# Linear attention and top-2 experts on one core: a running state for each batch's second half, bfloat16 bias rows, ids without repeated iotas, four dispatch buffers

## The diff under test

- Chunks 2 and 3 no longer take chunks 0 and 1 block by block. TensorE transposes the key features of chunks 0 and 1 (`k_rows`), a new `sum_state(n)` multiplies them with v and its column of ones, ScalarE copies the result (`to_state`), and `numerator(n, 1)` multiplies q of chunks 2 and 3 with it. The scores are four diagonal blocks and two off-diagonal ones. The q features get two buffers, since they are read one round later.
- The row constants (bias of v, shared bias, epsilon) were a float32r pair of high and low rows; they are now three bfloat16 terms at partitions 0, 32 and 64, all split by VectorE in `part_row`.
- The ids of the dispatched rows are float32, written by four iotas, one for each buffer; later batches add a constant on VectorE.
- The dispatch rows `ynb` have four buffers instead of three.

```diff
         wov = sb("wov", [P, D])
         wide = sb("wide", [P, 2, P])
 
-        bias_row, bias_hl = sb("bias_row", [LO + 1, 2, D]), sb("bias_hl", [LO + 1, 2, D], F32R)
-        eps_row, eps_hl = sb("eps_row", [LO + 1, 2, D + 1]), sb("eps_hl", [LO + 1, 2, D + 1], F32R)
-        pair_f, pair = sb("pair_f", [LO + 1, P]), sb("pair", [LO + 1, P], F32R)
+
+        sum_row, part_row = sb("sum_row", [LO + 1, N_ROW]), sb("part_row", [LO + 1, N_ROW], BF16)
+        rest_row = sb("rest_row", [LO + 1, N_ROW])
+        parts = sb("parts", [LO + 1, P], BF16)
         col = sb("col", [P, N_COL])
         row = sb("row", [P, D + NR])
         gate_sb = sb("gate_sb", [P, NR])
...
 
         arena = sb("arena", [P, 8 * TOK])
         xn = arena[:, 0:TOK].rearrange("p (c d) -> p c d", d=D)
-        xnT, q_exp, q_relu, qf, k_exp, k_relu, kf = [arena[:, i * TOK:(i + 1) * TOK] for i in range(1, 8)]
+
+        xnT, q_exp, q_relu, qf0, kf, k_relu, qf1 = [arena[:, i * TOK:(i + 1) * TOK] for i in range(1, 8)]
+        qf, k_exp = [qf0, qf1], kf
         back_low = [arena[:, 2 * i * TOK:2 * (i + 1) * TOK].rearrange("p (c k d) -> p c k d", k=TOP_K, d=D) for i in range(4)]
         v1 = [sb(f"v1_{i}", [P, CH, D + 1]) for i in range(2)]
         a_all = sb("a_all", [P, 10, P])
-        a_diag, a_off = a_all[:, 0:CH], a_all[:, CH:]
+
+
+        a_diag, a_pair, k_rows = a_all[:, 0:CH], a_all[:, CH:CH + 2], a_all[:, CH + 2:CH + 4]
+        state = a_all[:].rearrange("p k t -> p (k t)")[:, 2 * CH * P:2 * CH * P + D + 1]
         rden = sb("rden", [P, CH])
-        ynb_all = sb("ynb_all", [P, 3, TOP_K, CH, ROW])
-        ynb = [ynb_all[:, i] for i in range(3)]
+        ynb_all = sb("ynb_all", [P, YB, TOP_K, CH, ROW])
+        ynb = [ynb_all[:, i] for i in range(YB)]
 
 
         r_max, r_lg, r_ex = sb("r_max", [P, CH]), sb("r_lg", [P, CH, NR]), sb("r_ex", [P, CH, NR])
...
                 act_e.activation(seed[:, has], log_ve[:, has], ACT.Exp, scale=-0.5).then_inc(seed_done, 1)
 
             seed_of(0)
-            act_e.wait_ge(const_mm, 1)
-            act_e.activation(wov[:], bank[1][:, 0:D], ACT.Copy).then_inc(act_const, 1)
-            act_e.activation(bias_row[:], bank[1][0:LO + 1, D:3 * D].rearrange("p (k d) -> p k d", d=D), ACT.Copy).then_inc(act_const, 1)
-            act_e.wait_ge(dve_const, 2)
-            act_e.activation(bias_hl[:], bias_row[:], ACT.Copy)
-            act_e.activation(eps_hl[:], eps_row[:], ACT.Copy).then_inc(act_const, 1)
-            act_e.wait_ge(pool_const, 4)
-            act_e.activation(pair[:], pair_f[:], ACT.Copy).then_inc(act_const, 1)
+            def constants():
+                act_e.wait_ge(const_mm, 1)
+                act_e.activation(wov[:], bank[1][:, 0:D], ACT.Copy).then_inc(act_const, 1)
+                act_e.activation(sum_row[:, 0:2 * D], bank[1][0:LO + 1, D:3 * D], ACT.Copy).then_inc(act_const, 1)
 
             def norm1(n):
                 act_e.wait_ge(rstd_done, n + 1)
...
+                act_e.activation(state, bank[0][:, 0:D + 1], ACT.Copy).then_inc(state_ready, 1)
+
             def to_v1(n):
                 act_e.wait_ge(v_mm, n + 1)
                 if n > 1:
                     act_e.wait_ge(num_mm, 2 * (n - 1))
                 act_e.activation(v1[n % 2][:, :, 0:D], bank[3][:].rearrange("p (c d) -> p c d", d=D), ACT.Copy).then_inc(v_ready, 1)
 
-            def to_a_off(n):
-                act_e.wait_ge(off_mm, n + 1)
+            def to_pairs(n):
+
+                act_e.wait_ge(pair_mm, n + 1)
                 if n > 0:
                     act_e.wait_ge(num_mm, 2 * n)
-                act_e.activation(a_off[:, 0:4], bank[0][:].rearrange("p (k t) -> p k t", t=P), ACT.Copy).then_inc(off_ready, 1)
-                act_e.wait_ge(off2_mm, n + 1)
-                act_e.activation(a_off[:, 4:6], bank[2][:, 0:2 * P].rearrange("p (k t) -> p k t", t=P),
-                                 ACT.Copy).then_inc(off2_ready, 1)
+                    act_e.wait_ge(state_mm, n)
+                act_e.activation(a_all[:, CH:2 * CH], bank[0][:].rearrange("p (k t) -> p k t", t=P), ACT.Copy).then_inc(pair_ready, 1)
 
             def norm2(n):
-                b = n % 3
+                b = n % YB
                 act_e.wait_ge(rstd_done, n + 4)
-                if n >= 3:
-                    act_e.wait_ge(sent[b], sent_in(n - 3))
+                if n >= YB:
+                    act_e.wait_ge(sent[b], sent_in(n - YB))
                 for c in range(CH):
                     i = act_e.activation(ynb[b][:, 0, c, 0:D], acc[:, CH * n + c], ACT.Identity, bias=shift[:, 1, c:c + 1],
                                          scale=rstd[:, 1, c:c + 1])
...
 
+            constants()
             norm1(0)
             to_xnT(0)
             seed_of(1)
             for i in range(NB):
                 feature(i)
+                if i >= 1:
+                    to_state(i - 1)
...
                 if i + 1 < NB:
                     to_xnT(i + 1)
                 seed_of(i + 2)
-                to_a_off(i)
+                to_pairs(i)
                 if i >= 2:
                     route_exp(i - 2)
 
+            to_state(NB - 1)
             norm2(NB - 2)
             to_ynT(NB - 2)
             route_exp(NB - 2)
...
                 dve.scalar_tensor_tensor(shift[:, has], mv[:, has, :, 0], -1.0, rstd[:, has], ALU.mult, ALU.mult).then_inc(rstd_done, 1)
 
             def features(n):
-                if n > 0:
-                    dve.wait_ge(off2_mm, n)
                 dve.wait_ge(k_act, n + 1)
                 dve.scalar_tensor_tensor(kf, k_exp, 1.0, k_relu, ALU.min, ALU.add).then_inc(qk_ready, 1)
                 dve.wait_ge(q_act, n + 1)
-                dve.scalar_tensor_tensor(qf, q_exp, 1.0, q_relu, ALU.min, ALU.add).then_inc(qk_ready, 1)
+                if n > 1:
+                    dve.wait_ge(num_mm, 2 * (n - 1))
+                dve.scalar_tensor_tensor(qf[n % 2], q_exp, 1.0, q_relu, ALU.min, ALU.add).then_inc(qk_ready, 1)
 
             def diagonal(n):
                 dve.wait_ge(diag_mm, n + 1)
...
                 dve.wait_ge(place_step, 3 * n + 2)
                 dve.tensor_tensor(r_sel[:], onehot[:], r_pos[:].unsqueeze(1).to_broadcast([P, TOP_K, CH, NR]),
                                   ALU.mult).then_inc(place_step, 1)
-                if n >= 3:
-                    dve.wait_ge(sent[n % 3], sent_in(n - 3))
-                dve.reduce_sum(ynb[n % 3][:, :, :, D + 1], r_selw[:], AX_X)
+                if n >= YB:
+                    dve.wait_ge(sent[n % YB], sent_in(n - YB))
+                    dve.tensor_scalar(ynb[n % YB][:, :, :, D], ynb[n % YB][:, :, :, D], float(YB * TOP_K * TOK), None, ALU.add)
+                dve.reduce_sum(ynb[n % YB][:, :, :, D + 1], r_selw[:], AX_X)
                 dve.wait_ge(place_step, 3 * n + 3)
                 with nc.allow_low_precision(reason="whole numbers below 2**24"):
                     dve.reduce_sum(slot[:, n], r_sel[:], AX_X).then_inc(slot_ready, 1)
...
                     b2 = wt[i % NW][:, W_B2:W_BIAS].unsqueeze(1).to_broadcast([P, CH, D]) if kind == "t" else wq[i % 2][:, :, W_B2:W_BIAS]
                     if r >= NO:
                         dve.wait_ge(scattered[r % NO], scattered_in(r - NO))
-                    dve.tensor_copy(ids_of[:, r % 16], xg[r % 8][:, :, D].bitcast(U32))
+                    dve.tensor_copy(ids_of[:, r % 16], xg[r % 8][:, :, D])
                     dve.tensor_tensor(o_sb[r % NO][:], got, b2, ALU.add).then_inc(biased, 1)
...
             rsqrt(0)
 
             dve.wait_ge(pool_const, 4)
-            dve.memset(pair_f[0:1], 1.0)
-            dve.memset(pair_f[LO:], 1.0)
+            for k in (0, MI, LO):
+                dve.memset(parts[k:k + 1], 1.0)
             for g in range(2):
-                dve.memset(eps_row[:, g, D:], DEN_EPS)
-                dve.tensor_scalar(eps_row[:, g, 0:D], row[0:LO + 1, 0:D], DEN_EPS, None, ALU.mult)
+                e = R_EPS + g * (D + 1)
+                dve.memset(sum_row[:, e + D:e + D + 1], DEN_EPS)
+                dve.tensor_scalar(sum_row[:, e:e + D], row[0:LO + 1, 0:D], DEN_EPS, None, ALU.mult)
             dve.wait_ge(act_const, 2)
-            dve.tensor_tensor(bias_row[:, 0], bias_row[:, 0], row[0:LO + 1, 0:D], ALU.add).then_inc(dve_const, 1)
-            dve.wait_ge(dve_const, 2)
-            dve.wait_ge(act_const, 3)
-            dve.tensor_tensor(bias_hl[LO:], bias_row[LO:], bias_hl[LO:].bitcast(F32), ALU.subtract)
-            dve.tensor_tensor(eps_hl[LO:], eps_row[LO:], eps_hl[LO:].bitcast(F32), ALU.subtract).then_inc(dve_const, 1)
+            dve.tensor_tensor(sum_row[:, R_V:R_V + D], sum_row[:, R_V:R_V + D], row[0:LO + 1, 0:D], ALU.add).then_inc(part_step, 1)
+
+            dve.wait_ge(part_step, 1)
+            dve.tensor_copy(part_row[:], sum_row[:]).then_inc(part_step, 1)
+            dve.wait_ge(part_step, 2)
+            dve.tensor_tensor(rest_row[:], sum_row[:], part_row[:], ALU.subtract).then_inc(part_step, 1)
+            dve.wait_ge(part_step, 3)
```

(123 more changed lines are left out.)

2 lines of the change are left out of this document (1 added, 1 removed).

## The program it belongs to

```python
def _linear_attention(q, k, v):          # chunks of 128 tokens, 4 to a sequence
    def step(carry, inp):
        key_sum, kv_sum = carry
        qi, ki, vi = inp
        A = jnp.where(mask, jnp.einsum('bcd,bsd->bcs', qi, ki), 0.0)
        num = A @ vi + qi @ kv_sum
        den = A.sum(-1) + qi @ key_sum + EPS
        return (key_sum + ki.sum(1), kv_sum + ki.T @ vi), num / den[..., None]
x = chunk                                # (16, 512, 128) float32
n = layernorm(x)
q, k = elu(n @ Wq.T + bq) + 1, elu(n @ Wk.T + bk) + 1
x = x + (linear_attention(q, k, n @ Wv.T + bv) @ Wo.T + bo)
n = layernorm(x)
s = softmax(n @ gate_w.T)
idx = top_k(s + gate_b, 2)               # 2 of 8 experts, each D = F = 128
swiglu = lambda h: g * sigmoid(1.702 * g) * (l + 1)   # g = min(h[::2], 7), l = clip(h[1::2], -7, 7)
routed = sum over idx of s[e] * (swiglu((n @ w1[e].T + b1[e]) * (n @ w3[e].T + b3[e])) @ w2[e].T + b2[e])
x = x + routed + (swiglu((n @ sw1.T + sb1) * (n @ sw3.T + sb3)) @ sw2.T + sb2)
```

## Where the time went without the edit

| | |
|---|---|
| time, median of 3 runs (lowest to highest) | 485.51 us (483.31 to 486.33) |
| profiled execution, its time | 484.0 us |
| its span | 482.3 us |
| TensorE busy | 436.0 us, 90% |
| VectorE busy | 397.6 us, 82% |
| ScalarE busy | 265.6 us, 55% |
| GpSimd busy | 295.3 us, 61% |
| TensorE busy from 40 to 160 us (attention) | 116.57 us |
| TensorE busy from 250 to 400 us (feed-forward) | 149.21 us |

### One profiled run, no edit

The page is one execution under the profiler, slowest core; times in us unless marked ns, Lnnn a source line. Parts: engine busy times, 40 slices in busy tenths (PEclk is TensorE's granted clock), DMA queues, the critical chain, the costliest instruction groups (busy, mean ns, idle before and its releaser), DMA issues.

```text
span 482.3 us, 8583 instructions
## 1 busy us (share of the span) xinstructions
PE 436.0 (90%) x2294; PEld 299.9 (62%) x2294; DVE 397.6 (82%) x1414; ACT 265.6 (55%) x571; POOL 295.3 (61%) x321
## 2 busy tenths in 40 slices
PE   1798999999999999687999999999999999999860
PEld 1476777777777777654554565777666777754430
DVE  4356888888888887675999999998898888998987
ACT  3457777777777774334454555555555555543320
POOL 4000377777767676656777777777744566475960
PEclk9999999999999998767999999999999999999995
DMA  8970126222222223941465667886667764217985
GB/s 236 312 146 24 38 74 159 72 71 72 67 81 81 67 73 93 307 142 44 125 219 161 187 209 228 270 273 209 209 202 242 236 191 145 86 52 259 388 259 152
DMA packets 61457, 77.93 MB, mean 162 GB/s; under 512 B 8928, under 2 KB 42592, under 8 KB 61408
## 3 DMA queue, kind: packets, MB, share of 16 engines
q1 hardware_dynamic: 52960, 59.92, 41.6%
q0 software_dynamic: 8448, 17.45, 10.9%
HBM read 50.45 MB, written 26.72 MB: 160 GB/s over the span
## 4 chain that ended last, share of the span: by engine, by line
PE 63%; DVE 28%; issue 6%; ACT 2%; DMA 1%; SPq 0%; DVEq 0%; ACTq 0%
PE bank L1082 26%; PE bank L993 9%; PE bank L1105 9%; PE bank L1077 7%; PE bank L962 4%; DVE acc L606 4%; DVE stats L557 3%; PE bank L988 2%; DVE a_all L595 2%; DVE mv L562 2%; DVE r_idx L633 2%; DVE lin L747 1%; PE bank L966 1%; DVE acc L780 1%; DVE r_top L629 1%
## 5 line engine op out<-in xcount | busy, mean ns | idle before, releaser
L887 POOL DMA_INDIRECT disp<-ynb_all,slot x128 | 127.8, 998 | 101.2 <-DVE slot L664 66.8
L893 POOL DMA_INDIRECT res<-o_sb,ids_of x136 | 135.3, 995 | 63.2 <-issue 39.3
L1082 PE MATMUL bank<-xT,wt 128*128 128x512 f32 x160 | 80.4, 625 | 4.2 <-issue 2.8
L1082 PE MATMUL bank<-ynT,shared_w 128*128 128x512 f32 x128 | 58.7, 593 | 0.0
L993 PE MATMUL bank<-v,a_all 128*128 128x129 f32 x320 | 47.6, 299 | 0.0
L1082 PEld LDWEIGHTS bank<-xT,wt 128*128 128x128 f32 x160 | 28.5, 200 | 26.1 <-issue 23.1
L993 PEld LDWEIGHTS bank<-v,a_all 128*128 128x128 f32 x320 | 41.2, 204 | 4.3 <-issue 0.5
L500 ACT ACTIVATE glu<-gate_act 128x512 f32<-128x512 f32 x50 | 31.4, 628 | 19.1 <-DVE gate_act L737 18.9
L755 DVE SCALAR_TENSOR_TENSOR act<-lin,glu 128x512 f32<-128x512 f32 x50 | 39.3, 785 | 1.7
L1026 PE MATMUL bank<-arena 128*128 128x128 f32 (+2 forms) x224 | 39.2, 328 | 0.0
L1082 PEld LDWEIGHTS bank<-ynT,shared_w 128*128 128x128 f32 x128 | 22.6, 191 | 19.6 <-issue 18.9
(11 more groups left out here) (195 smaller groups left out, 914.9 us busy)
## 6 DMA issues: line engine op xcount, KB each, us to landing
wt<-wpack SPq DMA_DIRECT2D x20, 386.0 KB, 4.3
arena<-wpack SPq DMA_DIRECT2D x20, 386.0 KB, 4.1
xg_all<-disp SPq DMA_DIRECT2D x25, 260.0 KB, 4.2
ynb_all<-wpack SPq DMA_DIRECT2D x16, 386.0 KB
acc<-in_x SPq DMA_DIRECT2D x16, 256.0 KB, 5.3
ynb_all<-ynb_all SPq DMA_DIRECT2D x16, 256.0 KB, 2.9
arena<-res SPq DMA_DIRECT2D x8, 512.0 KB, 5.7
xg_all<-res SPq DMA_DIRECT2D x8, 512.0 KB, 6.3
```

Of the source, the lines that this page charges most:

```text
L887: pool.indirect_dma_start(out=disp, out_offset=bass.IndirectOffsetOnAxis(ap=slot[:, n, k, c:c + 1], axis=0), in_=ynb[b][:, k, c], in_offse ...
L893: pool.indirect_dma_start(out=res, out_offset=bass.IndirectOffsetOnAxis(ap=ids_of[:, j % 16, c:c + 1], axis=0), in_=o_sb[j % NO][:, c], in ...
L1082: pe.matmul(bank[k][:], w[:, k * P:(k + 1) * P], x, start=True, stop=True).then_inc(up_mm, 1)
```

## Expected

The prediction took TensorE's numerator and VectorE's work to bound the attention loop, and always-busy TensorE the feed-forward part. Terms 6 + 1.5 + 3.4 + 1 gave 12 us, 485.5 to 473.5; it predicted 474 us, 8 in 10 between 467 and 480.

## Timing with the edit

The kernel now needs 4.2% less time.

The changed kernel took 463.76 us (median of 4, 462.26 to 464.66) against 485.75 us for the kernel before in the same runs: ratio 0.958, 95% interval 0.9548 to 0.9613. The profiled execution took 463.93 us, its span is 462.1 us. It is faster, as forecast, and by almost twice as much as forecast (22 us instead of 12 us).

What follows compares the result with a forecast made beforehand.

Steps and rivals of the forecast that it cites:

- 0.4 us for each of 15 batches, 6 us: Attention loop: each of 15 batches was to become 0.4 us shorter, 6 us in all.
- the feed-forward term: Feed-forward part, TensorE always busy: 16 shared units with the bias matmul save 0.21 us each, 3.4 us.
- the bias matmul of 0.43 us gives back 0.21 us: Bias matmul on TensorE, 0.43 us long: was to give back about 0.21 us.
- the two epsilon matmuls save 0.3 us together: Numerator on TensorE: two epsilon matmuls of 0.31 us each should roughly halve in bfloat16, saving 0.3 us.
- the second half is four passes shorter, 0.52 us: Numerator's second half on TensorE: 10 passes instead of 14, at 0.13 us each, saving 0.52 us.
- the feared serial chain: Attention loop: the queued state copy makes TensorE wait 0.7 us more per batch than saved, 491 us; over 1% slower 0.03.
- a round gains 0.4 us, as VectorE has only its wait of 0.61 us to give: Attention loop: TensorE could save 0.8 us, but VectorE's 0.61 us wait and small additions leave 0.4 us a batch.
- the first norm starts earlier, counted as 1.5 us: Kernel start: the first norm's wait for the split rows, 8.44 to 10.35 us, goes; counted as 1.5 us.
- the last numerator brings 1 us: Last numerator, off the attention loop: was to bring about 1 us.
- the fourth buffer and the iotas lie off the path: Dispatch rows and ids: fourth buffer and iotas lie off the path because GpSimd has slack; no gain counted.

## Review

### Why the prediction was right in its direction and wrong in its size

**The largest single cause of the gain is the number of partitions that the row matmuls read.** The kernel adds constant rows (the bias of v, the shared bias, the epsilon of the denominator) by small matmuls among full 128-partition ones. Before, they read 33 partitions (two terms, at partitions 0 and 32, zeros between); in the changed kernel they read 65. Moving the second row of the old float32r pair from partition 32 to 64, one number in the kernel before, took it from 483.7 to 469.4 us (ratio 0.9719, interval 0.9669 to 0.9769). That is 14.3 us beside the 22 us of the whole change. The second cause is the running state, which alone took 483.3 to 474.9 us. The gains do not add up (new rows alone 17.6 us, state alone 8.3 us, both together 22.2 us), so neither has a fixed share of the 22 us: added to the state the rows bring 13.9 us, added to the rows the state brings 4.6 us. The changed kernel with its rows over 33 partitions was not run, so what the partitions are worth beside the state is not measured. The new bfloat16 rows squeezed back into 33 partitions, with the third term left out, took 476.7 us, against 465.6 us for the same rows over 65. With 65 partitions the type mattered little: the rows gained 15.6 us with float32r copies and 17.6 us with bfloat16.

**The step that failed is the size of the loop's gain: "0.4 us for each of 15 batches, 6 us".** The forecast was 6 us for the rounds, 1.5 for the start, 3.4 for the feed-forward part and 1 for the last numerator, 12 us in all. The starts in the two traces (spans 482.3 and 462.1 us) give 13.1 us from the k projection of batch 0 to that of batch 15, which is 0.87 us a batch, 1.65 us before it, 4.4 us from there to the first feed-forward matmul, and 1.1 us behind that. The loop itself was read rightly, and its bound too: a round can shrink by what VectorE waits. That bound was undercounted. VectorE waited 0.72 us a round and gave all of it, so that a steady round became 0.75 us shorter (11.22 to 10.47 us), where 0.4 us was counted; and the four rounds in which the pipeline fills, 3.9 us, and the stretch behind the last projection had gains of their own that were not priced. It was luck that the total came closer than its terms: the feed-forward term was 2.3 us too high.

Point by point:

- **That the bias matmul of 0.43 us gives back 0.21 us because it is bfloat16: right for its own slot, wrong in the reason and half of the cost.** In a shared unit the slot went from 0.42 to 0.22 us, but the unit from 4.95 to 4.55 us: 0.20 us came from the slot, 0.09 us from ahead of the row and 0.11 us from behind it. I read the length of the row's own record and not the distance between the records beside it. The Trainium skill, "TensorEngine Tiling (Array Packing)", section "Key Properties", says that changing the tiling mode drains TensorE, and that page lists modes of 64 rows and of 128 rows. That a row costs its neighbours 0.2 us more over 33 partitions than over 65 agrees with it. The trace names no mode, so that this is the mechanism is argued, not shown.
- **That the two epsilon matmuls save 0.3 us together: mis-sized.** With the new rows alone the numerator went from 3.15 to 2.46 us, 0.69 us, as the loss at the neighbours went too. Little of it is the type's: from one epsilon row to the next it is 1.16 us in float32r and 1.07 us in bfloat16 over 33 partitions, and 0.78 us over 65.
- **That the second half is four passes shorter, 0.52 us: right.** The state alone took the round from 11.22 to 10.73 us and the time to 474.9 us (ratio 0.983, interval 0.979 to 0.987). The state sum between the q and v projections did not lengthen the round, and the feared serial chain (state sum, its copy by ScalarE, second half of the numerator) did not form. Rows and state together shorten the numerator by 1.15 us, to 2.00 us.
- **That a round gains 0.4 us, as VectorE has only its wait of 0.61 us to give: the loop was right, the size wrong.** The 0.61 us is one round's wait. Summed over the rounds of 80 to 140 us, VectorE waited 3.6 us in five rounds, 0.72 us each, as the first fence below shows. From one round's 0.61 us I had taken off 0.2 us for the addition and for ScalarE's state copy; the addition costs 0.07 us, and for the copy no cost shows (with the state alone 0.49 of the 0.52 us arrived in the round). A steady round gained 0.75 us, and the average gain from batch 4 to batch 15 was 0.83 us (9.15 us in 11 rounds). What ends a round changed with it. The four kernels that have rows over 65 partitions and still the old numerator take 10.57 to 10.66 us a round, although their numerators take 2.46 or 2.55 us. In the one with the bfloat16 rows VectorE's wait is used up, and TensorE waits 0.5 us a round for ScalarE's normalised rows before it may turn them (second fence); its chain runs through TensorE and ScalarE alone (third fence). With the state the scores are shorter too, and the round is 10.40 us; with the ids counted on by VectorE, 0.07 us, it is 10.47 us. In the changed kernel the chain of a round runs through VectorE (last fence), which is now the limit of the loop.

The waits of the kernel before, 80 to 140 us (waiting line, releaser: us in total, times, longest):

```profile
DVE rden L602 <- PE bank L993: 3.6, 5, 0.8
```

The same view of the kernel with the new rows alone, where the wait for the numerator is no longer among the longest:

```profile
PE bank L970 <- ACT arena L428: 3.0, 6, 0.5
PE bank L1030 <- DVE chosen L644: 1.4, 5, 0.3
```

The chain that ended last from 105 to 130 us (start, length, what), of the kernel with the new rows alone:

```profile
113.08 1.54 ACT arena L428 x4
...
114.66 0.66 PE bank L970 x4
115.32 2.19 PE bank L1037 x14
```

And of the changed kernel:

```profile
122.40 0.15 DVE rden L616 x2
122.58 1.14 DVE acc L620 x4
123.74 0.88 DVE stats L571 x4
```

- **The rounds in which the pipeline fills were priced like the others: left out.** From the k projection of batch 0 to that of batch 4 the kernel gained 3.92 us, not four times 0.4. Of this, 2.0 us is the first batch alone, and there the clock has a part. In the kernel before, the 14 passes of scores of batch 0 took 3.58 us, against 2.36 us later in the same trace. From these lengths TensorE was at the lower of its two clock levels, although the granted clock reads 1.00 there, before its first recorded change at 26 us. In the changed kernel the transposes and scores of batch 0 took 2.91 instead of 4.33 us, at a granted clock of 0.69, so partly at the upper level. How much of this is the change and how much the clock was not separated. The other three batches gained 0.63 us each; likely more of what TensorE saves counts there because VectorE has less to do, but no run shows it.
- **That the first norm starts earlier, counted as 1.5 us: right.** The first k projection came 1.65 us earlier (12.16 instead of 13.81 us); with the second row moved to partition 64 alone it stayed at 13.80 us.
- **That the last numerator brings 1 us: the stretch brought 4.4 us.** Between the k projection of batch 15 and the first feed-forward matmul 27.04 us became 22.66 us. It holds two numerators. That of batch 14 went from 4.17 to 2.01 us. The shorter numerator saves 1.15 us of this, as in any round; the other 1.0 us is the clock, for in the kernel before the granted clock fell within it to the lower level (0.74 of full speed from 187.8 to 192.0 us, 1.2 instead of 2.4 GHz for part of it), after TensorE had waited 1.0 us for `chosen`, while the changed kernel had 1.00 there. From the last placement matmul to the first feed-forward matmul 10.27 us became 8.28 us. This part ran at the lower level in both kernels (0.51 and 0.50), where the 14 passes of the old second half take 3.17 instead of 1.67 us, so a saved pass counts almost double. The fall within batch 14 is that of one execution: with ids and buffers changed alone, and so the old numerator, the stretch took 25.43 us instead of 27.04.
- **That 16 shared units save 3.4 us: the units saved more, the stage less.** Each shared unit that TensorE limits gave 0.40 us. But the weights of the first mixed group landed 1.9 us late in the changed kernel. The last units are VectorE's, at 5.73 us each in both kernels, and the last of them took 5.72 instead of 4.81 us, as GpSimd still worked beside it. Behind the start of the last `act` another 1.7 us were lost: `act` itself ran 1.63 instead of 0.69 us, and the last down projection came after a wait of 4.4 us and ran at the lower clock level (granted 0.50 from 444.7 to 450.5 us, against 1.00 before). So the stage gained 1.1 us, not 3.4.
- **That the fourth buffer and the iotas lie off the path: right.** Alone they took 483.2 us beside 483.3 us (ratio 0.9962, interval 0.9926 to 0.9998), at most 0.7% faster.

### What to carry to other kernels

Price a small matmul among large ones by the starts of its neighbours, and not by its own record: here a saving of 0.2 us in the slot came with another 0.2 us at the two sides. Where such a matmul reads few partitions, try spreading the same rows over more of them: here it was one number, 32 to 64, for 14 us. When two engines share a loop, sum a wait over many rounds before saying what there is to gain, and name the engine that limits the next shorter round, since the terms stop adding up there: rows 17.6 and state 8.3 us alone, 22.2 us together.

### What the runs showed of the hardware

- A row matmul over 33 partitions and 512 columns, among matmuls over 128 partitions, cost 0.39 us more than one over 65 in float32r (unit 4.95 against 4.56 us) and 0.29 us more in bfloat16 (4.84 against 4.55 us). Only 33 and 65 partitions were run; where between them the cost ends is open.
- Over 65 partitions float32r and bfloat16 rows of 512 columns cost the same within 0.02 us of the unit (4.56 to 4.57 against 4.55 us). Over 33 partitions float32r cost 0.11 us more.
- VectorE's elementwise operations with all operands in SBUF lengthen while GpSimd adds from SBUF. In the changed kernel, the timeline near the end:

```profile
444.02 1.34 DVE L762 TENSOR_SCALAR lin<-lin 128x512 f32<-128x512 f32 x1
...
445.16 1.32 POOL L925 TENSOR_TENSOR acc<-acc,arena 128x512 f32<-128x512 f32 x1
445.40 1.63 DVE L770 SCALAR_TENSOR_TENSOR act<-lin,glu 128x512 f32<-128x512 f32 x1
```

  The same operations took 0.52 and 0.79 us on average over the run (page: 517 and 794 ns), and in the kernel before 0.43 and 0.69 us at 466.74 and 467.20 us, when GpSimd had finished. An operation that reads PSUM did not lengthen: `gate_act<-bank` took 0.74 us at 441.24 us beside GpSimd's addition, and 0.75 us at 419.14 us without. This agrees with the Trainium skill, "SBUF — State Buffer", section "SBUF: two separate sides", which says that the port pair shared by VectorE and GpSimd is locked by one instruction for its whole length. VectorE runs through the last shared units almost without a wait, so they take 5.73 us in both kernels although TensorE's part became shorter, and a gain on TensorE ends there.
